# Stacked keys of a Perceiver block loaded piece by piece, each piece waited for before the next is issued

## What was changed

In turn_in, called for 15 of the 16 pairs of batches, SyncE waits before the second and before the third piece until the four loads of the piece ahead have landed.

```diff
                     for piece in range(3):
+                        if piece:
+                            sp.wait_ge(k_stacked[piece - 1], 16 * K_COPIES * (2 * j + 3 + u))
                         sp.wait_ge(k_stored[piece], 16 * K_STORES * (2 * j + 3 + u))
                         if piece == 0:
                             sp.wait_ge(s["score_ps"], NB * (2 * j + 1 + u))
                         stack_keys(nc.sync, u, piece)
```

## What the kernel has to compute

```python
# x: (32, 64, 128), ctx: (32, 1601, 96), 16 heads of 8
q = (layernorm(x) @ Wq + bq)            # per head: (64, 8)
k = (ctx @ Wk + bk)                     # per head: (1601, 8)
v = (ctx @ Wv + bv)
attn = softmax(q @ k.T * 8 ** -0.5)     # per batch and head: (64, 1601)
x = x + (attn @ v) @ Wo + bo
```

## Baseline

| | before |
|---|---|
| median of 3 runs | 956.0 us |
| the profiled execution: own time, span of its trace | 953.09 us, 951.3 us |
| PE busy, TensorE matmul | 826.9 us (87%) |
| PE in the chain that ended last | 71% |
| queue of the kernel's own transfers: share of 16 engines' span | 50.3% |
| loads of stacked keys, 128.0 KB each | 256, median 4.1 us to landing |
| loads of stacked keys, 144.2 KB each | 128, median 4.1 us to landing |
| stores of keys, 128.0 KB each | 128, median 3.0 us to landing |
| loads of a context, 600.4 KB each | 32, median 6.2 us to landing |

### Its profile

The page is one execution under the profiler, slowest core; times in us unless marked ns, Lnnn a source line. Parts: engine busy times, 40 slices in busy tenths (PEclk is TensorE's granted clock), DMA queues, the critical chain, the costliest instruction groups (busy, mean ns, idle before and its releaser), DMA issues.

```text
span 951.3 us, 35522 instructions
## 1 busy us (share of the span) xinstructions
PE 826.9 (87%) x15910; PEld 563.9 (59%) x15910; DVE 506.4 (53%) x812; ACT 493.2 (52%) x552; POOL 91.9 (10%) x70
## 2 busy tenths in 40 slices
PE   6799999999899989999999899969656669977977
PEld 2457677667577677677677576735212245456466
DVE  3765744544535535535445445247699663354564
ACT  2156677767667667677667677823300122241522
POOL 2000000000000000000000000000256420000000
PEclk9999999999999999999999999989797799997989
DMA  7588587887796895896887797301100000000001
GB/s 201 134 261 192 128 193 174 174 183 169 152 196 150 170 193 140 177 206 148 165 186 174 156 194 166 93 3 42 26 0 0 0 1 1 0 1 1 0 1 45
DMA packets 88400, 109.31 MB, mean 115 GB/s; under 512 B 10048, under 2 KB 83776, under 8 KB 88000
## 3 DMA queue, kind: packets, MB, share of 16 engines
q1 hardware_dynamic: 88256, 107.09, 50.3%
HBM read 78.20 MB, written 27.28 MB: 111 GB/s over the span
## 4 chain that ended last, share of the span: by engine, by line
PE 71%; DVE 19%; issue 6%; DMA 2%; ACT 1%; DVEq 0%; SPq 0%; ACTq 0%
PE PS L452 17%; PE PS L367 11%; PE PS L488 11%; PE PS L357 10%; DVE arena L1223 4%; PE PS L244 4%; DVE arena L1215 3%; DVE arena L377 2%; DVE arena L379 2%; PE PS L684 2%; PE PS L252 2%; DMA arena<-ctx_t 2%; PE PS L231 2%; PE PS L425 2%; PE PS L933 1%
## 5 line engine op out<-in xcount | busy, mean ns | idle before, releaser
L527 ACT ACTIVATE arena<-PS 128x1024 f32<-128x1024 f32 (+1 forms) x416 | 403.0, 1021 | 195.3 <-PE PS L488 195.1
L452 PE MATMUL PS<-arena 128*32 128x128 f32 x6656 | 234.9, 274 | 15.1 <-issue 15.1
L452 PEld LDWEIGHTS PS<-arena 128*32 128x32 f32 x6656 | 191.8, 110 | 62.0 <-issue 52.4
L415 DVE COPY arena<-PS 128x512 f32<-128x512 f32 (+1 forms) x128 | 74.1, 589 | 185.0 <-PE PS L367 185.0
L488 PE MATMUL PS<-arena 64*128 64x128 f16 (+1 forms) x3328 | 137.1, 220 | 10.2 <-issue 7.3
L488 PEld LDWEIGHTS PS<-arena 64*128 64x128 f16 (+1 forms) x3328 | 98.4, 97 | 53.4 <-issue 31.1
L377 DVE TENSOR_SCALAR arena<-PS,WA 128x512 f16<-128x512 f32 (+1 forms) x128 | 81.0, 633 | 92.2 <-PE PS L357 92.0
L367 PE MATMUL PS<-WA,arena 96*32 96x128 f32 (+1 forms) x3264 | 116.5, 277 | 7.7 <-issue 5.3
L357 PE MATMUL PS<-arena,WA 96*32 96x512 f32 (+1 forms) x1024 | 110.3, 523 | 11.2 <-DMA arena<-ctx_t 8.1
L367 PEld LDWEIGHTS PS<-WA,arena 96*32 96x32 f32 (+1 forms) x3264 | 84.3, 109 | 22.9 <-issue 7.2
L432 POOL TENSOR_TENSOR arena<-arena,WA 128x512 f16<-128x512 f32 x32 | 33.3, 1041 | 555.5 <-PE PS L452 528.6
(11 more groups left out here) (181 smaller groups left out, 702.9 us busy)
## 6 DMA issues: line engine op xcount, KB each, us to landing
arena<-k_turn SPq DMA_DIRECT2D x256, 128.0 KB, 4.1
arena<-ctx_t SPq DMA_DIRECT2D x32, 600.4 KB, 6.2
arena<-k_turn SPq DMA_DIRECT2D x128, 144.2 KB, 4.1
k_turn<-arena SPq DMA_DIRECT2D x128, 128.0 KB, 3.0
k_turn<-arena SPq DMA_DIRECT2D x64, 144.2 KB, 2.9
WB<-w_b SPq DMA_DIRECT2D x1, 3402.5 KB, 13.9
arena<-arena SPq DMA_DIRECT2D x12, 128.0 KB, 2.4
X<-x_t SPq DMA_DIRECT2D x1, 1024.0 KB, 8.8
```

What stands on the lines that cost most here:

```text
L415: return V.tensor_copy(v_sb[u][0:rows, 4 * g:4 * g + n, :, 0:16], ps[0:rows, bank, 0:n * P].rearrange("p (n h m) -> p n h m", n=n, h=PAIRS))
L452: mm = PE.matmul(ps[32 * c:32 * c + 32, 4 + u, r * P:(r + 1) * P], v_sb[u][0:rows, i, h, :], p_sb[buf][0:rows, h * P:(h + 1) * P], start=( ...
L527: A.activation(p_sb[P_RING[NB * u + i]][0:rows, :].rearrange("p (a n) -> p a n", a=2), ps[0:rows, 2 * par:2 * par + 2, :], ACT.Exp, scale= ...
```

## Expected

SyncE's queue was to become the bound: 31.1 us of issuing plus 12.4 us of waits is 43.5 us per pair against 37.5 us. 15 x 6.0 = 90 us on 956 us gave 1046, rounded to 1045 us, range 1000 to 1095 us.

## Measured

The edit cost 8.8% of the run time.

The kernel takes 1038.4 us, median of 4 runs (1036.87 to 1042.6), against 956.0 us: 1.088 times the time of before, 95% interval 1.082 to 1.094. The profiled execution took 1036.89 us, its span is 1035.1 us. The time lies inside the predicted range, 7 us under the predicted value.

A forecast was written before the change was run, and what follows sets the result against it.

The forecast's parts named there:

- SyncE's queue is almost as full as TensorE, and its idle time swallows only part of the waits: Pair loop: SyncE needs 43.5 us against 37.5 us per pair; idle time covers 6.4 us, the other 6.0 us lengthen the period.
- 31.1 us of issuing per pair, 6.4 us idle: SyncE's queue in one 37.5 us pair: about 31.1 us of issuing stores, loads and contexts, 6.4 us of idle time.
- 3.1 us per wait, 12.4 us per pair: New waits in turn_in: landing 3.7 us less 0.6 us of issuing is 3.1 us each, four per pair 12.4 us.
- TensorE waits, for the late context of the second batch first: Pair loop: SyncE becomes the bound and TensorE waits, first for the second batch's context; 6.0 us per pair, 90 us in all.
- Loads without rivals land within 2.2 us, and four waits fit into the idle time: Rival for turn_in's loads: four waits of 1.6 us fit SyncE's idle time, kernel stays at 957 us; within 1%: chance 0.05.

## Looking back

### Why the prediction was right, and what was wrong inside it

**The cause.** SyncE issues contexts, stores and loads in one program order. The four waits for a landing, 3.08 us each (144.7 us in 47 waits between 100 and 600 us), add 12.2 us to what it does for a pair of batches, and it had only 8.1 us of idle time per pair. Everything that it issues behind a wait comes later, the contexts that TensorE needs among it. The pair took 36.46 us before and takes 42.22 us now; over 15 pairs that is 86 us, where the kernel grew by 82 us, from 956.0 to 1038.4 us. The loss is not that pieces land one after another: with all four waits kept, the stores issued by GpSimd and one context load issued earlier, the kernel took 946.6 us, 0.987 times the time of before on the same chip.

**"SyncE's queue is almost as full as TensorE, and its idle time swallows only part of the waits": right.** With the two waits of the first batch alone the kernel took 962.6 us (ratio 1.022), with those of the second alone 987.7 us (1.044), with all four 1.088 times the time of before: the first two, 5.1 us per pair, lengthened the pair by 0.5 us, the other two, 7.1 us, by 2.6 us, and all four, 12.2 us, by 5.8 us. So the first microseconds were nearly free.

**"31.1 us of issuing per pair, 6.4 us idle": both off, and they made up for other errors.** One stretch in the trace's timeline was read as uninterrupted issuing, but its two groups of six stores (6.88 and 6.17 us) held waits for VectorE's keys; when the keys are ready, six stores take 3.95 and 4.43 us. From all waits of the queue between 100 and 600 us (95.8 + 7.3 + 5.9 + 2.4 = 111.4 us over 13.7 pairs) the idle time was 8.1 us per pair and the rest 28.3 us. The pair chosen also took 37.5 us where the mean is 36.46 us. The prediction's own row had the warning in it: the wait for VectorE's keys alone came to 7 us per pair, more than the 6.4 us taken for all idle time.

**"3.1 us per wait, 12.4 us per pair": right.** 3.08 us and 12.2 us. The landing of 3.7 us that it was worked out from is that of the last of four loads (3.08 us of waiting and the 0.60 us of its issue), which is what is waited for; the median landing fell further, from 4.1 us to 3.3 us. That the figure chosen met the last one is in part luck, as no row showed it. The Trainium skill, "DMA: Bandwidth & Descriptors", section "Anatomy of one DMA", puts a fixed cost of about 2.0 us on a transfer, plus bytes over 436 GB/s, measured for transfers issued by GpSimd; for 128 KB that is an estimate of 2.3 us. For SyncE's loads here the trace doesn't agree: the shortest landing of a key load between 100 and 600 us was 2.8 us and the median 3.3 us, and the measured figures decide.

**Missing from the sum: the wait for stores.** The first stores of a pair are now issued 0.4 us behind a 600 KB context, and the stores' median landing went from 3.0 to 3.8 us. SyncE waited 18.8 us for them between 100 and 600 us, 1.6 us per pair, for which the prediction had nothing. With the context moved away from there the wait vanished, the stores landed in 2.9 us and the kernel fell from 1.088 to 1.071 times the time of before. So the sum is 28.3 + 12.2 + 1.6 us for the stores, + 1.1 us of other waits that stayed, - 1.0 us as issuing became a little shorter (this last term is what remains, not a measurement) = 42.2 us, against 43.5 us predicted. As growth it is 5.8 us per pair against 6.0 us predicted, and that nearness is luck: the idle time was 1.7 us larger than taken, and the terms that the prediction left out come to 1.7 us (1.6 + 1.1 - 1.0).

**"TensorE waits, for the late context of the second batch first": right, and more of a cause than it was given.** 88.6 us of idle time behind contexts stand ahead of the key matmuls, where the kernel before had 8.1 us. As long as SyncE's list is the longest thing, this is a symptom: with the context issued earlier and nothing else changed the kernel took 1013.7 us, 1.071 instead of 1.088 times the time of before. But behind the list there is a second limit that the prediction didn't have. The second batch's loads can start only when TensorE has done its turns (its steps that make keys and values from a context); the context is issued behind their waits; TensorE needs the context for its next turns. With SyncE's list cut short by moving the stores to GpSimd the kernel was still at 1.044 (1001.5 us, 40.0 us per pair), and issuing the context inside the loads took it to 0.987 (946.6 us, 36.5 us per pair). That the ring is what held it is argued from this and from the two engines' waits for each other, 28.9 and 39.8 us between 100 and 600 us. Worked out from rows, the ring was 38.8 us: TensorE's eight turns 16.7, a context load 0.5, twelve loads with two waits 15.9, the next issue 0.6, the context's landing 5.1. Why the pair took 1.2 us more isn't settled; SyncE waited 42.9 us in the same stretch, 3.4 us per pair, for the first batch's stores to land, for which the ring has no term.

**"Loads without rivals land within 2.2 us, and four waits fit into the idle time": didn't happen.** The shortest landing was 2.8 us. With the 8.1 us of idle time that were really there, about 2.0 us per wait would have fitted (an estimate, 8.1 / 4); the waits were 3.08 us.

**Open.** A kernel with GpSimd's stores, the early context and no waits was not run. So it is shown that a kernel with all four waits can be as quick as the one before; it isn't shown that they cost nothing in that arrangement, and the 1.3% below the time of before aren't put down to anything.

### What to carry to other kernels

A wait for a landing on an issuing queue is paid by everything that the queue issues behind it: add up the queue's own list per loop turn (issues, and waits of every kind, from the queue's waits over many turns and not from the length of one merged group) and compare it with the period before putting a wait there. If the list is full, the engine that idles will name an unrelated transfer, here a context; moving that transfer up helps fully only once the list is shorter, and shortening the list helps fully only once that transfer is moved. The Trainium skill, "DMA: Bandwidth & Descriptors", section "Rules for kernel authors", says that spreading transfers over the issuing engines brings no bandwidth and only saves issue time. The runs agree that it can be worth it without more bandwidth: with the context issued early, taking 12 stores per pair off SyncE brought the kernel from 1.071 to 0.987 times the time of before, at the same 109.3 MB moved. Not all of that is issue time, as the stores also no longer stood behind SyncE's waits: VectorE waited 4.4 us for them to land instead of 51.8 us, between 100 and 600 us.

### What the runs showed of the hardware

An idle stretch of TensorE was followed by slower matmuls. Stretches around one wait for a context in the kernel after (columns: us; busy us and instructions of PE, PEld, DVE, ACT, POOL; granted clock; share of the DMA engines; GB/s):

```profile
350.00:356.00 6.00, 6.00 (x148) 3.76 (x142) 3.83 (x6) 4.30 (x5) 0.56 (x1) 1.00 0.35 90
356.50:363.70 7.20, 0.00 (x0) 0.00 (x0) 0.85 (x4) 1.75 (x2) 0.00 (x0) 0.75 0.91 231
363.80:365.40 1.60, 1.60 (x8) 0.38 (x12) 0.00 (x0) 0.00 (x0) 0.00 (x0) 0.50 0.70 212
365.40:367.20 1.80, 1.80 (x38) 1.56 (x32) 1.31 (x2) 0.00 (x0) 0.00 (x0) 0.58 0.29 73
367.70:372.00 4.30, 4.30 (x108) 2.73 (x104) 2.21 (x3) 3.77 (x4) 0.00 (x0) 1.00 0.36 96
```

Before the wait the clock was granted in full (1.00, 2.4 GHz). Within the 7.2 us without a matmul it fell, and the first matmuls behind it ran at 0.50, 1.2 GHz. The timeline of TensorE shows the same eight matmuls at both levels:

```profile
363.76 1.93 PE L357 MATMUL PS<-arena,WA 96*32 96x512 f32 x8 [7.26 <-DMA arena<-ctx_t]
...
367.71 1.06 PE L357 MATMUL PS<-arena,WA 96*32 96x512 f32 x8
```

The first eight took 1.93 us, the later eight 1.06 us; the stretch between them was granted 0.58. Over the kernel TensorE's busy time rose from 826.9 to 847.6 us for the same 15,910 matmuls. What this adds to the kernel's time was not measured; where SyncE is the limit and TensorE waits anyway, it should be little.

Stores issued by GpSimd moved in fewer packets. With the stores on GpSimd its queue had 9,216 packets for 26.24 MB, and SyncE's queue 27,648 packets fewer than before (60,608 instead of 88,256) for the same 26.24 MB less: a third of the packets for the same bytes. They landed in about the same time (medians of 3.0 to 3.4 us in the three runs, against 2.9 to 3.0 us before the change).
